# Shared expert in wider turns before and after the routed tiles, bias adds inside them, and two more piece buffers in a projection

**Trace summary.** How to read it: one execution, slowest core, us unless ns; L and a number is a source line. 1 busy time by engine, 2 the same in 40 slices (tenths; PEclk the granted TensorE clock), 3 DMA queues, 4 the chain that set the end, 5 groups by cost and what they waited for, 6 DMA issues and landing times. The chain is left out here.

```text
span 3640.4 us, 114969 instructions
## 1 busy us (share of the span) xinstructions
PE 3356.3 (92%) x47180; PEld 2438.0 (67%) x47181; DVE 2708.2 (74%) x5463; ACT 2088.3 (57%) x2835; POOL 482.2 (13%) x805
## 2 busy tenths in 40 slices
PE   5799999999877999787999999999999998779998
PEld 3467777677545666442688888887888886456665
DVE  4699999999574222566999999999999995652224
ACT  2567777777521333164677777777777777113331
POOL 1000000000031444000000000000000000404440
PEclk7889999999989999898999999999999999789999
DMA  5611111111230111364011100011100000301114
GB/s 172 234 60 53 61 53 48 57 59 53 85 112 19 62 62 59 107 199 151 26 31 36 34 29 29 29 31 37 35 29 29 29 31 24 139 8 62 62 62 150
DMA packets 194860, 241.20 MB, mean 66 GB/s; under 512 B 31976, under 2 KB 160104, under 8 KB 194152
## 3 DMA queue, kind: packets, MB, share of 16 engines
q1 hardware_dynamic: 172548, 195.82, 16.9%
q0 software_dynamic: 13632, 37.24, 3.2%
q10 hardware_dynamic: 8228, 1.56, 0.2%
HBM read 128.36 MB, written 105.64 MB: 64 GB/s over the span
## 5 line engine op out<-in xcount | busy, mean ns | idle before, releaser
L1030 DVE TENSOR_REDUCE mxB<-MB 128x1 f32<-128x512 f32 x2048 | 1327.2, 689 | 9.1 <-PE MB L875 8.2
L994 ACT ACTIVATE PRB<-SB 128x1024 f32<-128x1024 f32 x1024 | 1047.1, 1026 | 310.4 <-PE SB L875 309.1
L875 PE MATMUL MB<-KSB,QSB 114*32 114x512 bf16 x8192 | 970.6, 387 | 22.8 <-DMA KSB<-kx_pieces 21.8
L875 PE MATMUL SB<-QSB,KSB 116*32 116x512 bf16 x8192 | 711.4, 380 | 0.0
L934 PE MATMUL OB<-PRB,VhB 128*32 128x256 f32 x8192 | 707.0, 380 | 0.9 <-ACT OsbB L986 0.7
L994 ACT ACTIVATE PRA<-SA 128x1024 f32<-128x1024 f32 (+1 forms) x576 | 562.6, 978 | 233.0 <-PE SA L875 230.6
L1030 DVE TENSOR_REDUCE mxA<-MA 128x1 f32<-128x512 f32 x768 | 504.5, 687 | 60.8 <-PE MA L875 46.0
L875 PE MATMUL MA<-KSA,QSA 96*32 96x512 bf16 (+3 forms) x5120 | 473.6, 356 | 30.2 <-DMA KSA<-k_pieces 19.6
L875 PEld LDWEIGHTS MB<-KSB,QSB 114*32 114x32 bf16 x8192 | 367.9, 95 | 133.3 <-DVE mxB L1030 39.3
L934 PEld LDWEIGHTS OB<-PRB,VhB 128*32 128x32 f32 x8192 | 398.0, 111 | 70.2 <-issue 13.4
L875 PEld LDWEIGHTS SB<-QSB,KSB 116*32 116x32 bf16 x8192 | 370.6, 98 | 74.2 <-ACT PRB L994 6.9
(11 more groups left out here) (329 smaller groups left out, 3865.0 us busy)
## 6 DMA issues: line engine op xcount, KB each, us to landing
QSA<-q_pieces SPq DMA_DIRECT2D x32, 384.0 KB
QSB<-q_pieces SPq DMA_DIRECT2D x32, 384.0 KB
KSA<-k_pieces SPq DMA_DIRECT2D x31, 384.0 KB
KSB<-k_pieces SPq DMA_DIRECT2D x31, 384.0 KB
XN_allA<-y_rows SPq DMA_DIRECT2D x32, 256.0 KB, 3.0
XN_allB<-y_rows SPq DMA_DIRECT2D x32, 256.0 KB, 3.0
q_pieces<-PCA SPq DMA_DIRECT2D x16, 384.0 KB, 3.0
k_pieces<-PCA SPq DMA_DIRECT2D x16, 384.0 KB, 3.2
```

The costliest lines, as they stand in the source:

```text
L875: last = nc.tensor.matmul(out[32 * j:32 * j + 32, :], weights[:, 32 * j:32 * j + 32], moving, start=start, stop=stop)
L994: nc.scalar.activation(PR[(u * NS + x) % NP][:, lo:], SP_[x % 2][:, lo:], ACT.Exp)\
L1030: last = nc.vector.tensor_reduce(out, scores_in, AX.X, ALU.max)
```

**Timings so far.**

| | us |
|---|---|
| median of three runs | 3640.7 |
| the profiled execution, its own time | 3642.16 |
| its span in the profile | 3640.4 |
| TensorE busy | 3356.3 (92%) |
| VectorE busy | 2708.2 (74%) |
| ScalarE busy | 2088.3 (57%) |
| GpSimd busy | 482.2 (13%) |
| mean granted TensorE clock | 0.958 |
| layer B, first normalisation starts | 3150.13 |
| layer B, second logits product ends | 3177.6 |
| layer B, first shared down starts | 3194.12 |
| one group's up, and one group's down, each, on TensorE (chain) | 6.9 |
| layer B, last routed output copied by VectorE | 3570.5 |
| layer B, first fetch of routed rows issued | 3573.30 |
| layer B, last join ends | 3633.1 |

**Reference program.**

```python
# x: 2 x 2048 tokens of 256; two layers, each attention and then this feed-forward part
x = x + attn_a(layernorm(x)); x = x + ffn(layernorm(x))
x = x + attn_b(layernorm(x)); x = x + ffn(layernorm(x))

def ffn(flat):                                   # 4096 tokens, 8 experts of 256 -> 512 -> 256
    router_probs = softmax(flat @ router_w + router_b)
    topk_probs, topk_idx = top_k(router_probs, 2)
    weights = zeros.at[token, topk_idx].add(topk_probs)
    shared_out = gelu(flat @ sw1 + sb1) @ sw2 + sb2          # every token
    expert_out = gelu(einsum('td,edh->teh', flat, rw1) + rb1) ... @ rw2 + rb2
    return shared_out + einsum('ted,te->td', expert_out, weights)

# attn_b, projection: q, k, v = x @ W.T + b, and from each head's q, k, v also three-component
# q_stp, k3, v3, with cross(k3, v3) used as further key rows
```

**Change tried.** The shared expert's down products of two tiles now share one PSUM bank, and one VectorE add takes both; five groups instead of four stand before the tile loop. Slot tables, ups and downs take turns in a new order. GpSimd adds the shared bias one tile at a time behind each of the first 32 routed stores, instead of at the start of the stage. The first two pieces of the next group's up stand before the last routed down. VectorE joins tiles of the finished groups before and between the remaining adds. In the projection of layer B the ring has six piece buffers, and ScalarE copies the turned input of the next group before it waits for the cross product.

```diff
--- before.py
+++ after.py
@@ -349,7 +349,7 @@
 
     extra = not causal
     NI = 6 if extra else 4
-    NPC = 4
+    NPC = NI
     STORED = 16 * len(Q_RUNS)
     assert len(Q_RUNS) == len(K_RUNS)
     NPQ = 5 if extra else 4
@@ -505,6 +505,8 @@
                             nc.scalar.activation(V1V2[row:row + XR, :], PE_[1][row:row + XR, :], ACT.Identity,
                                                  bias=big["xb"][row:row + XR, 2:3]).then_inc(s["vv_ready"], 1)
                         middle(n - 1)
+                        if more:
+                            copy_turned(1 - par, g + 1)
                         act.wait_ge(s["cross_ready"], g + 2)
                         nc.scalar.copy(PC[k % NPC][0:rows, 0, :], y[0:rows, :]).then_inc(s["y_ready"], 1)
                         continue
@@ -524,7 +526,7 @@
                     last.then_inc(s["qk_read"], 1)
                     if n >= 1:
                         middle(n - 1)
-                if more:
+                if more and not extra:
                     copy_turned(1 - par, g + 1)
                 middle(NI - 1)
 
@@ -1180,7 +1182,8 @@
 
     X = big["X"]
     again = out is None
-    HALVES = (range(0, NG // 2), range(NG // 2, NG))
+    HALVES = (range(0, 5), range(5, NG))
+    PAIRS = GT // 2
     TURN = 4
     CH = 4
     CT = TOP * NT // CH
@@ -1297,8 +1300,10 @@
             pool.iota(spare[:, :], pattern=[[P, ST]], base=TOP * T + P, channel_multiplier=1,
                       allow_small_or_imprecise_dtypes=True).then_inc(s["numbers"], 1)
 
-            for t in range(NT):
-                pool.wait_ge(s["xn_ready"], t + 1)
+            def add_bias(t):
+
+                if t < len(HALVES[0]) * GT:
+                    pool.wait_ge(s["sh_added"], t // 2 + 1)
                 xs = X[:, t * D:(t + 1) * D]
                 nc.gpsimd.tensor_tensor(xs, xs, big["sb2"][:, :], ALU.add).then_inc(s["biased"], 1)
 
@@ -1321,6 +1326,8 @@
                 nc.gpsimd.indirect_dma_start(
                     scratch["y_rows"][:, :], bass.IndirectOffsetOnAxis(ap=put[:, i:i + 1], axis=0),
                     ys[i % 4], None).then_inc(stored[i % 4], 16)
+                if i < NT:
+                    add_bias(i)
 
         @block.sync
         def _(sp):
@@ -1399,13 +1406,14 @@
 
                 pe.wait_ge(s["sh_gelu"], (g + 1) * HT)
                 for t in range(GT):
-                    k = g * GT + t
-                    if k >= 2:
+                    k = (g * GT + t) // 2
+                    if k >= 2 and t % 2 == 0:
                         pe.wait_ge(s["sh_added"], k - 1)
                     for m in range(HT):
-                        last = nc.tensor.matmul(YP[k % 2][:, 0:D], hTs[g % 2][:, m, t * P:(t + 1) * P],
+                        last = nc.tensor.matmul(YP[k % 2][:, t % 2 * D:(t % 2 + 1) * D], hTs[g % 2][:, m, t * P:(t + 1) * P],
                                                 big["w2"][:, SH, m, :], start=m == 0, stop=m == HT - 1)
-                    last.then_inc(s["sh_y"], 1)
+                    if t % 2:
+                        last.then_inc(s["sh_y"], 1)
 
             def prefix():
 
@@ -1464,22 +1472,24 @@
 
             every = range(HT)
             shared_up(0, every)
-            shared_up(1, every[0:2])
+            shared_up(1, every[0:3])
             prefix()
-            shared_up(1, every[2:])
+            shared_up(1, every[3:])
             shared_down(0)
+            shared_up(2, every)
             list_slots(0)
+            shared_down(1)
             list_slots(1)
-            shared_up(2, every)
-            shared_down(1)
+            shared_up(3, every)
             list_slots(2)
+            shared_down(2)
             list_slots(3)
-            shared_up(3, every)
-            shared_down(2)
+            shared_up(4, every)
             shared_down(3)
+            shared_down(4)
             pe.wait_ge(s["choice"], 3)
 
-            pe.wait_ge(s["sh_added"], len(HALVES[0]) * GT)
+            pe.wait_ge(s["sh_added"], len(HALVES[0]) * PAIRS)
             pe.wait_ge(s["indexed"], 2)
             turn_x(0, 0)
             turn_x(1, 1)
@@ -1492,14 +1502,16 @@
                     turn_x(i + 2, k + 2)
                 if not static or i + 1 < ST:
                     up(i + 1, k + 1)
+                if static and i + 1 == ST:
+                    shared_up(first, every[0:2])
                 down(i, k)
                 if not static or i + 1 < ST:
                     turn_h(i + 1, k + 1)
 
+            first = HALVES[1][0]
             tile_loop(pe, emit)
+            shared_up(first, every[2:])
             pe.wait_ge(s["ys_ready"], ST + 2)
-            first = HALVES[1][0]
-            shared_up(first, every)
             for g in HALVES[1]:
                 if g + 1 < NG:
                     shared_up(g + 1, every)
@@ -1528,7 +1540,7 @@
                         act.wait_ge(s["sh_ready"], g * HT + m + 1)
                         if m == 0 and g >= 2:
 
-                            act.wait_ge(s["sh_y"], (g - 1) * GT)
+                            act.wait_ge(s["sh_y"], (g - 1) * PAIRS)
                         nc.scalar.activation(hTs[g % 2][:, m, :], UP[(g * HT + m) % 2][:, :], ACT.Gelu,
                                              bias=big["b1"][:, SH, m:m + 1]).then_inc(s["sh_gelu"], 1)
 
@@ -1700,30 +1712,31 @@
                 dve.wait_ge(s["choice"], 2)
                 nc.vector.tensor_copy(eid[:, :], eid_f[:, :]).then_inc(s["choice"], 1)
 
-            def shared(g, after_tile=None):
-                for t in range(GT):
-                    k = g * GT + t
-                    dve.wait_ge(s["sh_y"], k + 1)
-                    dve.wait_ge(s["biased"], k + 1)
-                    xs = X[:, k * D:(k + 1) * D]
-                    nc.vector.tensor_tensor(xs, YP[k % 2][:, 0:D], xs, ALU.add).then_inc(s["sh_added"], 1)
-                    if after_tile:
-                        after_tile(k)
+            def add_pair(k):
+
+                dve.wait_ge(s["sh_y"], k + 1)
+                if k >= len(HALVES[0]) * PAIRS:
+                    dve.wait_ge(s["biased"], 2 * k + 2)
+                xs = X[:, 2 * k * D:(2 * k + 2) * D]
+                nc.vector.tensor_tensor(xs, YP[k % 2][:, :], xs, ALU.add).then_inc(s["sh_added"], 1)
 
             mark(0)
+            add_pair(0)
+            add_pair(1)
             mark(1)
-            shared(0)
             mark(2)
+            add_pair(2)
+            add_pair(3)
+            mark(3)
             choose()
-            shared(1)
-            mark(3)
             index()
-            shared(2)
-            shared(3)
+            for k in range(2 * PAIRS, len(HALVES[0]) * PAIRS):
+                add_pair(k)
 
             def combine_tile(t):
 
                 dve.wait_ge(fetched[t // 2 % 4], 32 * (t // 8 + 1))
+                dve.wait_ge(s["biased"], t + 1)
                 xs = X[:, t * D:(t + 1) * D]
                 parts = yg[t // 2 % 4].rearrange("p (k t) d -> p k t d", k=TOP)
                 nc.vector.scalar_tensor_tensor(xs, parts[:, 0, t % 2, :], w[0][:, t:t + 1], xs, ALU.mult, ALU.add)\
@@ -1765,23 +1778,25 @@
                     nc.vector.bn_stats(big["stats"][:, t, :], X[:, t * D:(t + 1) * D]).then_inc(s["measured"], 1)
 
 
-            first = HALVES[1][0] * GT
-
-            def join(k):
-                for t in range(2 * (k - 1 - first), 2 * (k - first)):
-                    if t >= 0:
-                        if t >= first:
-                            dve.wait_ge(s["sh_added"], t + 1)
-                        combine_tile(t)
+            def join(n):
+
+                if n >= len(HALVES[0]) * PAIRS:
+                    dve.wait_ge(s["sh_added"], n + 1)
+                for t in (2 * n, 2 * n + 1):
+                    combine_tile(t)
                     if t >= 2:
                         measure(t - 2)
 
-            for g in HALVES[1]:
-                shared(g, join)
-            dve.wait_ge(s["sh_added"], NT)
-            for t in range(2 * (NT - 1 - first), NT):
-                combine_tile(t)
-                measure(t - 2)
+            pairs = list(range(len(HALVES[0]) * PAIRS, NG * PAIRS))
+            joined = 0
+            for k, upto in zip(pairs, (5, 6, 10, 11, 12, 14)):
+                for n in range(joined, upto):
+                    join(n)
+                joined = upto
+                add_pair(k)
+            dve.wait_ge(s["sh_added"], NG * PAIRS)
+            for n in range(joined, NT // 2):
+                join(n)
             measure(NT - 2)
             measure(NT - 1)
             if again:
```

**Effect.** Run time went down by 2.6%.

| | before | after |
|---|---|---|
| median, us | 3641.46 (4 runs) | 3546.76 (4 runs, 3544.14 to 3548.56) |
| ratio | 1 | 0.974 (95%: 0.9723 to 0.9757) |
| profiled span, us | 3640.4 | 3545.7 |
| TensorE busy | 3356.3 (92%) | 3323.4 (94%) |
| VectorE busy | 2708.2 (74%) | 2676.9 (75%) |

The change made the kernel 94.7 us faster. The next rows are of the changed kernel, the view of single lines: shortest/median/longest in ns, then first and last start. They mark the borders of its last feed-forward stage: the first normalisation (L1582), the first and the last shared down (L1413), the first routed transpose (L1440), the last routed copy (L1758) and the last join (L1745).

The account below looks back on a forecast made before the run. The prediction took TensorE to set the pace of the routed tile loop in both feed-forward stages, unchanged. Gains around it and in layer B's projection summed as 2 x (7 + 10 + 18) + 9 = 79 us: 3562 us, range 3547 to 3588.

Parts of the forecast that it names:

- The start of each stage: Before the first shared down: VectorE's normalisations need about 13 us instead of 22.8, then transposes, copies and logits limit; 7 us a layer.
- The projection of layer B: ScalarE's 15.0 us wait for stored pieces and TensorE's 14.6 us for the turned copy shrink; most of one counts: 9 us.
- The stretch from the first shared down to the tile loop: TensorE runs five downs and three ups without waiting, about 60 us, with one group more done: 10 us a layer gained.
- The stretch behind the loop: Three groups left instead of four, VectorE joins finished tiles early: 18 us a layer, 2 us delay of last tile taken off.
- Five groups of the shared expert before the loop instead of four: After the loop three groups are left instead of four, 13.8 us less of TensorE; part of the 18 us a layer.
- The price in the loop: Counter-case: 32 bias adds in the tile loop hold VectorE's copies and TensorE, 49 us; near 3650 us; chance of slower 0.02.

**Why the prediction was wrong.**

The forecast was 3562 us with a range from 3547 to 3588; measured were 3546.76. The direction held. Of the four terms of the sum two were too small: the start of the two feed-forward stages by 11.3 us together and the projection of layer B by 5.3. The other two came out within 1 us.

- **The start of each stage, from the first normalisation to the first shared down, forecast 7 us a layer, measured 13.1 and 12.2: the step that failed.** It said that VectorE would need about 13 us for its 32 normalisations instead of 22.8 once GpSimd's adds were gone from beside them, and that TensorE's transposes, copies and logits would then limit. VectorE needs 10.4 us: 13 is 32 records of 405 ns, but these overlap, as they start 0.32 us apart. And the limit was itself made in large part by what the change removed. Before, TensorE waited between single transposes, was granted 1.2 GHz (clock share 0.50) for the first 13 us, and was busy for 21.90 us with this work. After, the first logits run at 1.00, their product takes 592 ns at the median instead of 1057, and the same work keeps TensorE busy for 13.61 us. So about the whole 12.4 us that VectorE saved came through. With GpSimd's adds alone put back in front, each normalisation took 787 ns again, the granted clock fell to 0.63, the stretch grew by 12.8 and 12.7 us, and the kernel took 3572.23 us.
- **Why the adds slow the normalisation.** The Trainium skill, "SBUF — State Buffer", section "Who interferes with whom", says that VectorE in a two-port mode and GpSimd contend for a shared pair of SBUF ports, that whoever issues first has the pair for its whole instruction, and that the other is blocked meanwhile. The trace of the kernel before agrees with it: a normalisation lasts 0.81 us beside an add of 0.77 and ends 0.15 us after it, time after time, and a pair passes in 0.73 us. In which mode this `tensor_scalar` runs, no run shows directly.
- **The projection of layer B, forecast 9 us, measured 14.3** (178.3 to 164.0). The prediction counted most of one of two waits, ScalarE's for stored pieces (15.0 us) and TensorE's for the turned copy (14.6 us). Both count, though neither in full: with four piece buffers instead of six the stage took 170.2 us, with the copy of the turned input back behind the cross product 173.9, where kernels with the same projection averaged 165.2. So the copy's place is worth 8.7 us and the two more buffers 5.0.
- **The stretch from the first shared down to the tile loop, forecast 10 us a layer, measured 8.4 and 10.6.** TensorE no longer waits 13.9 us for an add behind two slot tables, and passes five groups in 60.3 us in layer B instead of four in 70.9. What carries most of this is that a bank holds two tiles: with one tile to a bank TensorE waited 10.06 and 2.51 us, did the next products at a lower clock, and the stretch took 76.6 and 76.7 us. That kernel took 3585.98 us; it lost 41 of the 94.7 us, more than any other edit that was tried. Its fourth slot table also had to move ahead of the third down, so the split between bank and that move was not measured; TensorE's only two waits there are on adds, and none on a slot table. The new order of ups, downs and tables was not put back by itself. An estimate from these traces: the 68.8 and 70.9 us of four groups before and 13.8 for a fifth group's up and down make 82.6 and 84.7, so without the shared banks the order would be worth 6 to 8 us a layer.
- **The stretch behind the loop, forecast 18 us a layer with 2 us of delay in the loop taken off.** Measured with the loop: 16.6 in layer A and 18.6 in layer B, and 1.1 more at the very end. VectorE idled 15.8 us there for the first shared output; now it joins finished tiles, and waits 6.24 us for the first fetch. With joins only after the first shared output the kernel took 3563.55 us, 7.2 and 8.1 us later in the two stages.
- **Five groups of the shared expert before the loop instead of four** are not a source of the gain. The prediction counted on three groups being left behind the loop, 13.8 us less of TensorE. With four in front and banks, order and early joins kept the kernel took 3540.99 us, ratio to before 0.9733 (0.9717 to 0.9749) against 0.974 (0.9723 to 0.9757): the fifth group only moves time from one side of the loop to the other.
- **The price in the loop did not come.** The prediction's strongest case against itself was that GpSimd's adds, now in the loop, would hold VectorE's copies there, for 49 us in all. With or without the adds in it the loop took 306 to 307 us; its 1.3 to 2.0 us over before come with the two early pieces of the next up ahead of the last routed down. The adds last 740 ns there, and VectorE's copy out of PSUM takes 691 ns, with an add beside it (24 of 71 in each layer) as without. The same section of the Trainium skill says that a VectorE instruction with at most one SBUF input, outside the two-port modes, does not contend with GpSimd, and for this copy the trace agrees. VectorE's other instruction in the loop, which adds the bias of the routed output, never ran beside one of GpSimd's adds.

The main cause of the outcome, stated outright: TensorE and VectorE stopped waiting for each other in the stretches around the tile loop, and TensorE kept the higher clock there; the two feed-forward stages became 38.1 and 42.5 us shorter. By the medians, two tiles to a bank carry the largest measured share (41 us lost without), GpSimd's adds out of the normalisation 28 us, and the early joins 19 us; by the traces, the projection's two parts carry about 14 us. These shares overlap: what the banks save behind the loop depends on the joins there. They are not a sum.

**What to carry to other kernels.**

Before a stretch is declared bound by TensorE, look at the clock it was granted there: durations taken while it waits in small pieces can be durations at 1.2 GHz, as here, and removing the wait then shortens the work itself too. When the time of a row of instructions is forecast, take the busy time of the group and not the count times the mean, since records overlap. Give an engine that fills PSUM enough room to run on while its reader does something long, two outputs to a bank if they fit. Put GpSimd's elementwise work beside VectorE instructions that read PSUM, not beside its SBUF-to-SBUF ones. When work is moved across a loop, try the order and the buffers without the move: here the kernel without it was no slower (3540.99 us against 3546.76).

**What the runs showed of the hardware that was not expected.**

- A wait of 10.06 us costs more than itself: the 16 products after it took 5.61 us instead of 3.6, at a granted clock of 0.64. Even after 2.51 us of waiting, 17 us after the longer wait had ended, the next 16 took 5.41 us, and behind the loop, after 4.03 us of waiting, they took 6.70.
- VectorE's normalisation and GpSimd's add, run together, passed a pair in 0.73 us, about the length of the add alone (740 ns), while VectorE's record grew from 404 to 811 ns. Alone, the normalisations pass in 0.32 us each.
- ScalarE can wait 13.7 us for stores in a stage of 170 us, and the two more buffers that take the wait away shorten the stage by only 5.0 us.
